# Vision tower: when the q and k weights are loaded, rounded and split in the opening of the kernel

## The chip, the cores and the metric

The kernel runs on one NeuronCore of one Trainium2 chip. The metric is the device time of one execution in microseconds (us); lower is better. Times inside the kernel are given in us from the start of the profiled span.

## What is computed

The reference is a patch tokenizer at three patch sizes, one layer of attention with relative positions, and one feed-forward layer. 32 images of 64x64x3 give 1 + 64 + 16 + 4 = 85 tokens of 192 numbers each.

```python
h = concat(cls_tok, patches8 @ W0 + b0, patches16 @ W1 + b1, patches32 @ W2 + b2)   # (32, 85, 192)
# attention on layernorm(h), 8 heads, keys of 64, values of 96
content = einsum('bhtk,bhsk->bhts', q * K**-0.5 + r_w_bias, k)
rel     = relative_shift(einsum('bhtk,rhk->bhtr', q * K**-0.5 + r_r_bias, pos_emb @ Wrk))
h = h + softmax(content + rel) @ v @ Wo + bo
h = h + gelu(layernorm(h) @ Win.T + bin) @ Wout
```

## The kernel before, in words

Every engine has an instruction stream of its own, and semaphores tie the streams together. The 32 images go through the layer in eight quads of four images (340 tokens, three tiles of up to 114). The opening, up to the first quad's attention, is what the change touches.

**Tokenizer.** TOK_TILES lists 21 tiles: two "fine" ones (8x8 patches of two images each), four "mid", one "large" (index LARGE = 6), then fourteen more fine ones. TensorE forms a tile (line 766) in one of six PSUM banks, so tile i waits for the add of tile i - 6. VectorE adds the bias (add_bias, line 1193) and counts `tok_add`. ScalarE's queue writes the first seven tiles to a scratch tensor in HBM (lines 1150 and 1158; the mid and large ones are the "coarse" writes). SyncE's queue (SP) writes the fourteen later ones (line 584). When the coarse writes, the first fine writes and the class tokens have landed, ScalarE's queue reads the first quad back (`h_in`, line 1166).

**Layer norm of quad 0.** VectorE does statistics (line 1217) and aggregation (1204) in norm1 part 0, placed before the add of tile 18 (FIRST_ROWS). GpSimd makes the reciprocal deviation (lines 666, 668). VectorE normalises into `xn` after the last add (line 1210), and counts `ln1_step` to 9. TensorE transposes `xn` (line 784), ScalarE rounds the result (`x_hi`, `x_b`, line 1026) and VectorE makes what is left over (`x_lo` and the second half of `x_b`, line 1227).

**Weights in two parts.** The wide weight matrix has 192 rows: w_a holds rows 0 to 127, w_b the other 64, twice. Its columns are in three groups, WIDE_GROUPS: q and k (1024 columns, group 0), v (768, group 1) and the feed-forward's (768, group 2). For each group ScalarE rounds the raw weights to the fp32r format (`w_hi`, `w_bhi`; round_weights, lines 1125 and 1126) and GpSimd subtracts the rounded from the raw (`w_lo`, `w_blo`; split, line 650), counting `w_split`. The q, k products (line 799) begin once `w_split` is 2; the v products (line 813) once it is 4. The raw q, k weights of w_b lie in the buffer of `q_sb`.

**The order of the loads.** SP issues at the start: w0, w1, the pixels and large weights 1 and 3, early fine pixels, the q, k weights (both parts, line 496 and 497), the late fine pixels, w_rk, windows, rr_bias, rw_bias, ident, b_o. Late pixels are read from tile 12 on. ScalarE's queue issues the rest. v and feed-forward weights are loaded by SP after its fine writes and after quad 0's `h_in` (lines 585 to 587).

**Relative bias.** VectorE computes `bias_cols` = rr_bias - rw_bias (line 1345) before the add of tile 8 (LARGE + 2); it waits there for both biases. TensorE's windowed_keys (line 731) comes ahead of tile 18, ScalarE copies its result into `p_sb` (line 1169), and bias_bands (line 825) comes behind tile 20. ScalarE's stream runs: coarse writes, round_weights(0), wait for the writes, `h_in` loads, `p_sb` copies, x_hi, then the q, k evacuations (line 1039) with round_weights(1) behind product 3 and round_weights(2) behind product 7. GpSimd's stream runs: split(0), reciprocal deviation of quad 0, wait for `ln1_step` 9, split(1), that of quad 1, split(2).

**After the opening** TensorE's products follow a plan by quad and slot; each engine walks the same plan.

Of the kernel before, what the change touches and what calls it, by code (L numbers as in the profile page):

```python
# [273 lines left out]
def build(nc, ins, out):  # L274
    with ExitStack() as ctx:
# [6 lines left out]
        def sem(name):  # L282
# [77 lines left out]
        w_a_raw = arena_o[:, 0:WCOLS]  # L360
# [33 lines left out]
        ld = {n: sem("ld_" + n) for n in (  # L394
            "w0", "fine0", "fine", "late", "pix0", "pix1", "pix2", "pix3", "w1", "w20", "w21", "w22", "w23", "btok", "qk", "v", "rk", "rwb",
            "o", "in", "bin", "out", "const")}
# [45 lines left out]
        def w_b_raw(c0, c1):  # L442
            return w_b_first[:, c0:c1] if c1 <= WV else w_b_late[:, c0 - WV:c1 - WV]
# [50 lines left out]
        def _(sp):  # L494
# [18 lines left out]
            sp.dma_start(pix_early_rows, ins["pix_early"]).then_inc(ld["fine"], 16)  # L513
            load_weights("qk", WQ, WV)
            sp.dma_start(pix_late_rows, ins["pix_late"]).then_inc(ld["late"], 16)
            sp.dma_start(w_rk, ins["w_rk"]).then_inc(ld["rk"], 16)
            sp.dma_start(windows, ins["windows"]).then_inc(ld["rk"], 16)
            sp.dma_start(rr_bias[:, :], ins["rr_bias"]).then_inc(ld["rwb"], 16)
            sp.dma_start(rw_bias[:, :], ins["rw_bias"]).then_inc(ld["rwb"], 16)
            sp.dma_start(ident[:, :], ins["ident"]).then_inc(ld["const"], 16)  # L520
# [114 lines left out]
        def _(pool):  # L635
# [7 lines left out]

            def split(group):

                c0, c1 = WIDE_GROUPS[group]
                for part, (raw, hi, lo) in enumerate(((w_a_raw[:, c0:c1], w_hi, w_lo),
                                                      (w_b_raw(c0, c1), w_bhi, w_blo))):
                    pool.wait_ge(w_hi_done, 2 * group + part + 1)
                    nc.gpsimd.tensor_tensor(lo[:, c0:c1], raw, hi[:, c0:c1].bitcast(F32),  # L650
                                            ALU.subtract).then_inc(w_split, 1)
# [53 lines left out]

            split(0)
            work["norm1"](0, 0, 0)
            pool.wait_ge(ln1_step, 9)
            split(1)
            work["norm1"](1, 1, 0)  # L710
# [311 lines left out]
        def _(act):  # L1022
# [98 lines left out]

            def round_weights(group):
                c0, c1 = WIDE_GROUPS[group]
                act.wait_ge(ld[("qk", "v", "in")[group]], 32)
                nc.scalar.copy(w_hi[:, c0:c1], w_a_raw[:, c0:c1]).then_inc(w_hi_done, 1)
                nc.scalar.copy(w_bhi[:, c0:c1], w_b_raw(c0, c1)).then_inc(w_hi_done, 1)

# [31 lines left out]

            round_weights(0)  # L1160
            act.wait_ge(coarse_wr, COARSE_WRITES * 16)
# [3 lines left out]
            for j, (t0, rows) in enumerate(TILES):  # L1165
                act.dma_start(h_in[0:rows, 0, j, :], h_rows[t0:t0 + rows, :]).then_inc(h_ld[0], 16)
            for pair in range(2):
                act.wait_ge(p_mm, pair + 1)
                nc.scalar.copy(p_sb[:, 2 * pair:2 * pair + 2, RPAD:], (pt_ps, s_ps[1])[pair][:, 0:2 * RWIN].rearrange(
                    "p (h w) -> p h w", h=2)).then_inc(p_done, 1)  # L1170
# [3 lines left out]
            for kind, q, n in PROLOGUE:  # L1174
                if kind in work:
                    work[kind](q, q, n)
                if (kind, n) == ("qk", 3):
                    round_weights(1)
                if (kind, n) == ("qk", 7):
                    round_weights(2)  # L1180
            act.wait_ge(ld["bin"], 16)
# [4 lines left out]
        def _(dve):  # L1186
# [155 lines left out]
            for i in range(len(TOK_TILES)):  # L1342
                if i == LARGE + 2:
                    dve.wait_ge(ld["rwb"], 32)
# [81 lines left out]
```

## Time and profile before

| what | value |
|---|---|
| median of the runs (2) | 407.04 us (406.28 to 407.8) |
| the profiled execution, its own time | 408.06 us |
| its span | 406.0 us |
| outside the span | 2.06 us |
| TensorE busy with matmuls | 387.4 us, 95% of the span |
| TensorE loading weights | 354.0 us, 87% |
| VectorE busy | 259.0 us, 64% |
| ScalarE busy | 176.0 us, 43% |
| GpSimd busy | 91.9 us, 23% |
| granted TensorE clock | 1.00 over the whole span |

Engine names in rows: PE is TensorE, PEld its weight loads, DVE VectorE, ACT ScalarE, POOL GpSimd, SP SyncE. A q behind a name (SPq, ACTq) is the engine's sequencer issuing a DMA: the time there is that of the issue, not of the transfer. In a timeline row the numbers are start and length, and the bracket holds the idle time of the engine ahead of it and what ended it. Rows that merge several instructions give one span for them and a count x.

### The profile page before, as it was taken

The numbers are of one execution on the slowest core, as the hardware profiler recorded it, in microseconds if no ns is written. First come the engines' busy times: TensorE is split into PE (matmuls) and PEld (weight loads), VectorE is DVE, ScalarE is ACT, GpSimd is POOL, SyncE is SP. The second block draws the span as 40 slices with busy tenths as digits, with TensorE's granted clock in tenths as the row PEclk, the third lists the DMA queues.
The fourth block names the chain that finished last, engine by engine and source line by source line (L and its number), as shares of the span: only waits on it lengthen the run. The fifth ranks groups of instructions, "written<-read, shape, count | busy, mean of one in ns | idle before, by whom it ended". The sixth has DMA issues, their size and how long they took to land.

```text
span 406.0 us, 15482 instructions
## 1 busy us (share of the span) xinstructions
PE 387.4 (95%) x6558; PEld 354.0 (87%) x6558; DVE 259.0 (64%) x678; ACT 176.0 (43%) x356; POOL 91.9 (23%) x125
## 2 busy tenths in 40 slices
PE   8979999999999999999999998999999998999997
PEld 5977898879889999999999898999999997888877
DVE  1136558886948674977669574767588675774631
ACT  0031555533652348333743366244733465238341
POOL 3032452310512022312221031202231121121300
PEclk9999999999999999999999999999999999999999
DMA  8965585762453143423343144314442234320000
GB/s 303 380 179 167 181 196 146 195 159 57 108 127 89 26 126 92 98 64 87 98 114 82 34 119 102 100 27 117 103 97 64 57 79 115 88 64 11 10 19 27
DMA packets 43700, 43.72 MB, mean 108 GB/s; under 512 B 27040, under 2 KB 35568, under 8 KB 43536
## 3 DMA queue, kind: packets, MB, share of 16 engines
q1 hardware_dynamic: 41312, 39.30, 37.0%
q10 hardware_dynamic: 2288, 3.41, 2.4%
q8 instruction: 52, 0.85, 0.9%
q14 instruction: 16, 0.13, 0.1%
q0 software_dynamic: 32, 0.02, 0.0%
HBM read 20.11 MB, written 14.27 MB: 85 GB/s over the span
## 4 chain that ended last, share of the span: by engine, by line
PE 79%; DMA 6%; DVE 6%; issue 3%; SPq 2%; ACT 1%; POOL 1%; POOLq 0%; DVEq 0%; ACTq 0%
PE work_ps L799 11%; PE work_ps L912 11%; PE work_ps L813 11%; PE work_ps L948 10%; PE work_ps L973 10%; PE ot_ps L897 7%; PE work_ps L825 6%; DMA rw_bias<-in_rw_bias 5%; PE s_ps L866 5%; PE pt_ps L879 5%; DMA arena_v<-in_w_b 1%; PE work_ps L933 1%; PE work_ps L766 1%; PE work_ps L784 1%; DVE smax L1265 1%
## 5 line engine op out<-in xcount | busy, mean ns | idle before, releaser
L683 POOL TENSOR_TENSOR arena_p<-arena_p,precip 85x340 f32<-85x340 f32 x64 | 48.1, 752 | 217.3 <-DVE precip L1278 217.3
L1276 DVE TENSOR_REDUCE psums<-arena_p 85x4 f32<-85x340 f32 x64 | 31.5, 492 | 43.0 <-ACT arena_p L1057 42.8
L1057 ACT ACTIVATE arena_p<-shifted 85x340 f32<-85x340 f32 x64 | 30.4, 485 | 61.2 <-DVE shifted L1267 61.1
L912 PE MATMUL work_ps<-w_o,arena_o 128*114 128x192 f32 (+1 forms) x280 | 50.2, 328 | 1.7 <-issue 1.0
L1244 DVE TENSOR_TENSOR arena_r<-work_ps,rel_bias 85x464 f32<-85x464 f32 x64 | 37.7, 629 | 18.2 <-PE work_ps L825 18.1
L973 PE MATMUL work_ps<-w_out,hid 128*114 128x192 f32 (+1 forms) x276 | 49.0, 329 | 0.1
L912 PEld LDWEIGHTS work_ps<-w_o,arena_o 128*114 128x114 f32 (+1 forms) x280 | 44.7, 178 | 2.8 <-issue 2.7
L1066 ACT COPY arena_p<-pt_ps 85x340 f32<-85x340 f32 x64 | 27.9, 436 | 42.2 <-PE pt_ps L879 42.0
L973 PEld LDWEIGHTS work_ps<-w_out,hid 128*114 128x114 f32 (+1 forms) x276 | 44.0, 178 | 1.3 <-issue 1.1
L897 PE MATMUL ot_ps<-arena_p,arena_v 85*32 85x85 f32 x1536 | 35.3, 238 | 0.9 <-issue 0.9
L897 PEld LDWEIGHTS ot_ps<-arena_p,arena_v 85*32 85x32 f32 x1536 | 28.9, 109 | 8.0 <-issue 5.3
L1267 DVE TENSOR_TENSOR shifted<-st_sb,smax 85x340 f32<-85x340 f32 x64 | 33.8, 529 | 2.2
L825 PE MATMUL work_ps<-p_sb,q_sb 64*32 64x116 f32 (+1 forms) x1536 | 32.0, 262 | 1.6 <-DVE y_sb L1311 0.8
L879 PE MATMUL pt_ps<-ident,arena_p 85*85 85x85 f32 x256 | 31.3, 244 | 0.8 <-POOL arena_p L683 0.7
L1265 DVE TENSOR_REDUCE smax<-st_sb 85x4 f32<-85x340 f32 x64 | 31.5, 492 | 0.3
L879 PEld LDWEIGHTS pt_ps<-ident,arena_p 85*85 85x85 f32 x256 | 27.5, 154 | 4.6 <-POOL arena_p L683 1.5
L1085 ACT ACTIVATE hid<-work_ps,b_in 128x340 f32<-128x340 f32 x48 | 26.2, 545 | 11.9 <-PE work_ps L948 11.7
L866 PE MATMUL s_ps<-k_sb,q_sb 64*32 64x85 f32 (+1 forms) x1536 | 27.0, 235 | 3.2 <-issue 2.4
L1048 ACT COPY v_tiles<-work_ps 114x384 f32<-114x384 f32 (+1 forms) x48 | 22.0, 474 | 17.7 <-PE work_ps L813 16.9
L1257 DVE TENSOR_TENSOR st_sb<-s_ps,arena_r 85x340 f32<-85x340 f32 x64 | 29.6, 503 | 0.0
L1039 ACT ACTIVATE q_sb<-work_ps,rw_bias 128x340 f32<-128x340 f32 x32 | 17.3, 544 | 28.2 <-PE work_ps L799 28.2
L825 PEld LDWEIGHTS work_ps<-p_sb,q_sb 64*32 64x32 f32 (+1 forms) x1536 | 24.3, 103 | 5.8 <-issue 1.3
(125 smaller groups left out, 753.3 us busy)
## 6 DMA issues: line engine op xcount, KB each, us to landing
r_scratch<-arena_r SPq DMA_DIRECT2D x64, 116.0 KB
arena_r<-r_scratch SPq DMA_DIRECT2D x32, 212.5 KB
arena_v<-v_tiles SPq DMA_DIRECT2D x16, 240.0 KB
arena_v<-v_tiles SPq DMA_DIRECT2D x16, 144.0 KB
r_scratch<-arena_r SPq DMA_DIRECT2D x32, 58.0 KB
out_h<-y_sb SPq DMA_DIRECT2D x16, 85.5 KB
h_scratch<-arena_p SPq DMA_DIRECT2D x14, 96.0 KB, 2.1
h_in<-h_scratch SPq DMA_DIRECT2D x14, 85.5 KB
```

The costliest lines, as they stand in the source:

```text
L683: nc.gpsimd.tensor_tensor(probn[:, buf], prob[:, buf], precip[:, buf].unsqueeze(2).to_broadcast([T, HH, T]), ALU.mult).then_inc(probn_done, 1)
L799: last = nc.tensor.matmul(bank[:, 0:NT], w[:, c:c + 128], x[:, :], start=(p == 0), stop=(p == len(passes_of) - 1))
L813: last = nc.tensor.matmul(bank[0:rows, 0:HH * VD], x[:, tok], w[:, c:c + HH * VD], start=(i == 0), stop=(i == len(passes_of) - 1))
L825: last = nc.tensor.matmul(banks[half][t0:t0 + n, w:w + RW], columns(rows, hh, t0, n), p_sb[rows, hh, at:at + RW], start=True, stop=True)
L866: last = nc.tensor.matmul(s_ps[half][t0:t0 + n, hh * T:(hh + 1) * T], q_sb[p:p + KD, par, hh, first:first + n], k_sb[p:p + KD, par, hh, to ...
L879: last = nc.tensor.transpose(pt_ps[0:T, hh * T:(hh + 1) * T], probn[:, buf, hh, :], ident[0:T, 0:T])
L897: last = nc.tensor.matmul(ot_ps[row:row + 32, c * T:(c + 1) * T], v_sb[0:T, par, img, 2 * hh + half, v0:v0 + 32], pt_sb[:, buf, hh, :], st ...
L912: last = nc.tensor.matmul(bank[0:rows, 0:D], ot_sb[:, c, t0:t0 + rows], w_o[:, c, :], start=(c == 0), stop=(c == OC - 1))
L948: last = nc.tensor.matmul(bank[:, 0:NT], w[:, c:c + 128], x[:, :], start=(i == 0), stop=(i == len(passes_of) - 1))
L973: last = nc.tensor.matmul(bank[0:rows, 0:D], hid[:, m, t0:t0 + rows], w_out[:, m, :], start=(m == 0), stop=(m == MH - 1))
L1244: nc.vector.tensor_tensor(raw_sb[0:T, n % RAW_RING, :, half, :], ps[0:T, 0:HH * RW].rearrange("p (h w) -> p h w", h=HH), rel_bias[0:T, hal ...
L1265: nc.vector.reduce_max(smax[:, half], st_sb[:, half], AX.X).then_inc(max_done, 1)
```

## The change

Four edits, all in the opening:

- SP issues rr_bias and rw_bias right behind the early pixels, where the q, k weights stood. The q, k weights are now issued after a wait for `tok_add` of 7 (the add of the large tile), ahead of ident, b_o and the fine writes; their two parts count on semaphores of their own (`qk`, `qkb`).
- VectorE computes `bias_cols` before the add of tile 6 and not of tile 8.
- ScalarE rounds the q, k weights after it has issued the `h_in` loads, and waits for each part by itself. The v weights are rounded in two pieces, behind q, k products 2 and 4, where both were behind product 3.
- GpSimd splits only w_a of group 0 ahead of quad 0's reciprocal deviation; w_b of group 0 follows once quad 0 is normalised (`ln1_step` 9).

```diff
@@ block.sync
             sp.dma_start(pix_early_rows, ins["pix_early"]).then_inc(ld["fine"], 16)
-            load_weights("qk", WQ, WV)
+            sp.dma_start(rr_bias[:, :], ins["rr_bias"]).then_inc(ld["rwb"], 16)
+            sp.dma_start(rw_bias[:, :], ins["rw_bias"]).then_inc(ld["rwb"], 16)
             sp.dma_start(pix_late_rows, ins["pix_late"]).then_inc(ld["late"], 16)
             sp.dma_start(w_rk, ins["w_rk"]).then_inc(ld["rk"], 16)
             sp.dma_start(windows, ins["windows"]).then_inc(ld["rk"], 16)
-            sp.dma_start(rr_bias[:, :], ins["rr_bias"]).then_inc(ld["rwb"], 16)
-            sp.dma_start(rw_bias[:, :], ins["rw_bias"]).then_inc(ld["rwb"], 16)
+            sp.wait_ge(tok_add, LARGE + 1)
+            sp.dma_start(w_a_raw[:, WQ:WV], ins["w_a"][:, WQ:WV]).then_inc(ld["qk"], 16)
+            sp.dma_start(w_b_raw(WQ, WV), ins["w_b"][:, WQ:WV]).then_inc(ld["qkb"], 16)
@@ block.gpsimd
-            def split(group):
+            def split(group, parts=(0, 1)):
 ...
-            split(0)
+            split(0, (0,))
             work["norm1"](0, 0, 0)
             pool.wait_ge(ln1_step, 9)
+            split(0, (1,))
             split(1)
@@ block.scalar
-            def round_weights(group):
+            def round_weights(group, part):
                 c0, c1 = WIDE_GROUPS[group]
-                act.wait_ge(ld[("qk", "v", "in")[group]], 32)
-                nc.scalar.copy(w_hi[:, c0:c1], w_a_raw[:, c0:c1]).then_inc(w_hi_done, 1)
-                nc.scalar.copy(w_bhi[:, c0:c1], w_b_raw(c0, c1)).then_inc(w_hi_done, 1)
+                if group == 0:
+                    act.wait_ge(ld[("qk", "qkb")[part]], 16)
+                else:
+                    act.wait_ge(ld[("v", "in")[group - 1]], 32)
+                if part == 0:
+                    nc.scalar.copy(w_hi[:, c0:c1], w_a_raw[:, c0:c1]).then_inc(w_hi_done, 1)
+                else:
+                    nc.scalar.copy(w_bhi[:, c0:c1], w_b_raw(c0, c1)).then_inc(w_hi_done, 1)
@@
-            round_weights(0)
             act.wait_ge(coarse_wr, COARSE_WRITES * 16)
 ...
                 act.dma_start(h_in[0:rows, 0, j, :], h_rows[t0:t0 + rows, :]).then_inc(h_ld[0], 16)
+            round_weights(0, 0)
+            round_weights(0, 1)
@@
-                if (kind, n) == ("qk", 3):
-                    round_weights(1)
+                if (kind, n) == ("qk", 2):
+                    round_weights(1, 0)
+                if (kind, n) == ("qk", 4):
+                    round_weights(1, 1)
                 if (kind, n) == ("qk", 7):
-                    round_weights(2)
+                    round_weights(2, 0)
+                    round_weights(2, 1)
@@ block.vector
             for i in range(len(TOK_TILES)):
-                if i == LARGE + 2:
+                if i == LARGE:
                     dve.wait_ge(ld["rwb"], 32)
```

## Rows read from the trace of the kernel before

**Rows 1.** The page: shares by engine of the chain that ended last.

```profile
PE 79%; DMA 6%; DVE 6%; issue 3%; SPq 2%; ACT 1%; POOL 1%; POOLq 0%; DVEq 0%; ACTq 0%
```

**Rows 2.** That chain in order of time, first 50 us: start, length, what.

```profile
6.92 20.97 DMA rw_bias<-in_rw_bias
27.91 1.60 DVE bias_cols L1345
...
38.77 5.15 DMA arena_v<-in_w_b
...
43.94 0.84 ACT w_hi L1125
...
46.75 1.80 POOL w_blo L650
...
48.59 5.62 PE work_ps L813 x30
```

**Rows 3.** Timeline of TensorE in the opening.

```profile
26.07 1.57 PE L766 MATMUL work_ps<-k_sb,arena_r 96*128 96x192 f32 x8
29.84 1.57 PE L766 MATMUL work_ps<-k_sb,arena_r 96*128 96x192 f32 x8 [2.19 <-DVE arena_p L1193]
...
36.12 0.29 PE L825 MATMUL pt_ps<-p_sb,bias_cols 64*32 64x116 f32 x3
...
38.71 0.40 PE L799 MATMUL work_ps<-x_hi,w_hi 128*128 128x340 f32 x1 [0.33 <-ACT x_hi L1026]
...
40.18 0.32 PE L799 MATMUL work_ps<-x_hi,w_hi 128*128 128x340 f32 x1
...
46.53 1.91 PE L825 MATMUL work_ps<-p_sb,q_sb 64*32 64x116 f32 x96 [0.76 <-ACT q_sb L1039]
```

**Rows 4.** Timeline of GpSimd and VectorE in the opening.

```profile
23.00 0.36 DVE L1193 TENSOR_TENSOR arena_p<-work_ps,rel_bias 128x192 f32<-128x192 f32 x1 [7.44 <-PE work_ps L766]
...
27.02 2.35 POOL L650 TENSOR_TENSOR w_lo<-arena_o,w_hi 128x1024 fp32r<-128x1024 f32 x1 [22.29 <-ACT w_hi L1125]
...
29.33 2.40 POOL L650 TENSOR_TENSOR w_blo<-q_sb,w_bhi 128x1024 fp32r<-128x1024 f32 x1
29.44 0.61 DVE L1193 TENSOR_TENSOR arena_p<-work_ps,rel_bias 128x192 f32<-128x192 f32 x2
...
33.02 0.87 DVE L1217 BATCH_NORM_STATS2 ln_stats<-h_in 114x6 f32<-114x192 f32 x3
...
34.31 0.19 POOL L666 TENSOR_TENSOR ln_rstd<-ln_mv,eps 128x3 f32<-128x3 f32 x1 [2.58 <-DVE ln_mv L1204]
34.59 0.88 POOL L668 TENSOR_TENSOR ln_rstd<-ln_rstd,neg_half 128x3 f32<-128x3 f32 x1
...
36.50 0.95 DVE L1210 TENSOR_SCALAR xn<-h_in,ln_mv,ln_rstd 114x192 f32<-114x192 f32 x3
```

**Rows 5.** Timeline of ScalarE and its DMA issues in the opening.

```profile
23.39 1.17 ACTq L1158 DMA_DIRECT2D h_scratch<-arena_p  x2
24.60 1.28 ACT L1125 ACT_TABLE_LOAD   x1 [24.60 <-DVE arena_p L1193]
25.89 1.04 ACT L1125 CAST w_hi<-arena_o 128x1024 fp32r<-128x1024 f32 x1
...
28.91 1.20 ACTq L1166 DMA_DIRECT2D h_in<-h_scratch  x3
...
34.08 0.44 ACT L1169 COPY p_sb<-s_ps 128x338 f32<-128x338 f32 x1
```

**Rows 6.** Timeline of SyncE's DMA issues, the fine writes.

```profile
24.04 14.05 SPq L584 DMA_DIRECT2D h_scratch<-arena_p  x14
```

**Rows 7.** DMA issues: KB each, us to landing; first two of 0 to 60, then 24 to 26.

```profile
h_scratch<-arena_p SPq DMA_DIRECT2D x14, 96.0 KB, 2.1
arena_r<-in_pix_late SPq DMA_DIRECT2D x1, 864.0 KB, 21.0
...
h_scratch<-arena_p ACTq DMA_DIRECT2D x1, 48.0 KB, 5.0
```

More of the change, by code:

```diff
@@ L394, in build @@
         ld = {n: sem("ld_" + n) for n in (
-            "w0", "fine0", "fine", "late", "pix0", "pix1", "pix2", "pix3", "w1", "w20", "w21", "w22", "w23", "btok", "qk", "v", "rk", "rwb",
+            "w0", "fine0", "fine", "late", "pix0", "pix1", "pix2", "pix3", "w1", "w20", "w21", "w22", "w23", "btok", "qk", "qkb", "v", "rk", "rwb",
             "o", "in", "bin", "out", "const")}
@@ L642, in _ @@
             nc.gpsimd.memset(h1[:, :, :], 0.0).then_inc(cleared, 1)
-            def split(group):
+            def split(group, parts=(0, 1)):
                 c0, c1 = WIDE_GROUPS[group]
-                for part, (raw, hi, lo) in enumerate(((w_a_raw[:, c0:c1], w_hi, w_lo),
-                                                      (w_b_raw(c0, c1), w_bhi, w_blo))):
+                for part in parts:
+                    raw, hi, lo = ((w_a_raw[:, c0:c1], w_hi, w_lo), (w_b_raw(c0, c1), w_bhi, w_blo))[part]
                     pool.wait_ge(w_hi_done, 2 * group + part + 1)
```

## The prediction

> **What bounds the kernel now.** I read the chain that ended last first. 79% of it is TensorE [rows 1], and from 50 us on it is nearly all matmuls back to back: nothing in this change touches that part, so whatever the change gives or takes is a shift of everything behind the opening. Next I read the same chain in order of time, up to the first v products at 48.59 [rows 2]. It holds one foreign piece at the front, the load of rw_bias, issued at 6.92 and landed at 27.89, then bias_cols on VectorE, 1.60 us. The timeline of TensorE then gives the stalls that can be removed [rows 3]: 2.19 us ahead of 29.84, where tile 14 waits for a bank because VectorE stood at bias_cols and not at its adds; 0.76 us ahead of 46.53, where the relative products wait for the last q evacuation, which on ScalarE stood behind the rounding of the v weights (begun at 43.94 [rows 2]); and 0.15 us ahead of 48.59, the v weights' second split, which ended at 46.75 + 1.80 = 48.55 [rows 2]. Between the first q, k product at 38.71 and the second at 40.18 lie 1.47 us; a product that waits for nothing takes 0.78 us by the timeline (five matmuls at 0.155), so 0.69 us of that is waiting for x_lo and x_b. TensorE can give at most 2.19 + 0.69 + 0.76 + 0.15 = 3.79 us here, and the change adds one new wait against it.
>
> **Biases earlier, bias_cols ahead of the large tile's add.** The biases now queue right behind the early pixels and ahead of the late ones. VectorE stands idle for 7.44 us, up to 23.00, in the large tile's products [rows 4], so it has time for bias_cols there as long as the biases land before 22.4; late pixels issued only 0.5 us or so later, behind 1 MB of weights, landed at 5.05 + 21.0 = 26.05 [rows 7], and 1 MB of weights is no longer ahead of either. I cost it at nothing. If they landed later than 22.4 it would cost microsecond for microsecond, up to the 2.19 us that it cost before. The stall of 2.19 us goes, and all of TensorE up to bias_bands moves up by 2.2: bias_bands from 36.12 to 33.9, the last add's end to 34.4, and the normalise could start at 34.3 and end at 35.25 (before: 36.50 + 0.95 = 37.45 [rows 4]). Late pixels move up in the queue too, and stay ahead of tile 12 at 26.07 [rows 3].
>
> The 1.60 us of bias_cols also has an owner: it began at 27.91 inside w_lo's split on GpSimd (27.02 to 29.37) and ended 0.14 us behind it [rows 2, 4], while adds that read PSUM ran at 0.3 us each inside the next split [rows 4]. The Trainium skill (SBUF — State Buffer, Who interferes with whom) says that VectorE and GpSimd share one pair of ports under an exclusive lock; in its section on the two sides of SBUF it names VectorE operations with two SBUF inputs among those that take it. By that rule bias_cols alone would be a fraction of 1.60 us, and GpSimd has nothing to do at its new place; by the row alone it is 1.60 us. Both fit into the idle 7.44 us. The rule bears on a chance instead: the new split of w_b runs beside x_lo and x_b, which read PSUM and one SBUF operand, and by it they would not be held, as the adds are not.
>
> **q, k weights behind the large add.** SP passes its wait at about 23.4 (the large tile's add, 23.00 + 0.36), issues the weights at 23.45 and 23.9, ident and b_o behind them, and its first fine write at 25.25 instead of 24.04 [rows 6]. 14 writes at 0.6 us end at 34.0 at the earliest, and the last waits for the last add at 34.4; so the v weights are issued from 35.0, w_b at 35.6 (before: 38.77 [rows 2]). The nearest row for landing is that one, 5.15 us for 384 KB behind another 384 KB. For 512 KB I take between 4.5 and 6.9 us (that row times 512/384): w_a lands about 28.2, w_b about 30.
>
> **Rounding behind the h_in loads: the new chain.** ScalarE now must wait for the coarse writes first. Call their landing C. Then come, in order and from rows: three issues 1.20, the table load 1.28 (it sits at the first ScalarE computation, and used to be hidden at 24.60), rounding of w_a with its hand-over 1.13 (25.89 to 27.02) [rows 5]; split of w_a 2.35; reciprocal deviation 0.19 and 0.88 with gaps 1.20; normalise 1.00 [rows 4]. The sum is C + 8.16. The other branch, h_in landing at most 4.11 behind C (28.91 to 33.02), statistics to aggregate 1.25, then 1.20 and 1.00, gives at most C + 7.56. So the normalise ends at the later of 35.25 and C + 8.16, and the point where the new chain begins to cost is C = 27.1.
>
> What is C? Before it was 23.94 + 5.0 = 28.9 [rows 7], the same instant at which the h_in issue starts [rows 5]. A write of the same kind in a quiet queue lands in 2.1 us [rows 7], which would make C 26.0; the upper end is the coarse write landing only with both weight loads, 23.9 + 6.9 = 30.8. Before, the last coarse write had the late pixels, w_rk, the biases, ident, b_o and older coarse writes around it; now it has the 1 MB of weights, issued at the same moment. I take 3.75 us, C = 27.7, between the two rows. The normalise then ends at 35.86, 1.6 us earlier than before.
>
> The Trainium skill (DMA: Bandwidth & Descriptors, Queues, rings and completion order) speaks against this: a completion increment lands only after every earlier write of the same DMA engine, across its queues. By it the coarse writes wait for weight packets that started ahead of them. What that does here is the second rival; that C was 5.0 us and not 2.1 in a full queue fits it but doesn't prove it.
>
> **Behind the normalise.** GpSimd splits w_b, 2.40 us [rows 4], from 35.9 to 38.3, and TensorE starts the q, k products at 38.4 rather than 38.71. By then x_lo and x_b (1.9 us behind the transposes before) are done, so product 1 starts at 39.2 and not 40.18: 0.98 us gained. This is the added wait; queued behind it on TensorE is everything. TensorE stands about 1.6 us there; it stood 2.19 us before and the granted clock stayed 1.00, so I count no clock loss. The p_sb copies behind the roundings end near 33.2 (30.2 + 2 x 1.04 + 2 x 0.44), ahead of bias_bands at 33.9; w_b may land up to 31.7 before that costs.
>
> v weights land at 35.6 + 5.15 = 40.8. Product 2 ends at 40.9, its evacuation at 41.5, first v rounding 42.35, product 4's evacuation 42.95, second rounding 43.8, product 6's evacuation 44.6; product 7 ends at 44.8. The wait of 0.76 us is gone. GpSimd's v splits run to 46.1, the relative products (1.91 us [rows 3]) to 46.7, so the 0.15 goes as well. v products start at 46.7 instead of 48.59.
>
> **Sum.** 0.98 + 0.76 + 0.15 = 1.89, less a few hundredths for hand-overs: 1.85 us. Against the profiled execution's 408.06 that is 406.2. That execution lies 1.02 above the median of 407.04, and a new median is compared with medians: 405.2 us.
>
> **Rivals.**
> *Full gain.* The coarse writes land by 27.1, as the 2.1 us row suggests. The normalise ends at 35.25 and the gain is 2.5 us: 404.5. For it: after 26 us few bytes are left in the queue before, and the late pixels are out of the way sooner. Against: 1 MB starts just then.
> *Coarse writes held by the weights (the other side).* Place: ScalarE's wait ahead of the h_in loads. Price: one for one behind 27.1. At C = 28.9, as before, the gain is 0.65 us (406.4); from C = 29.6 the kernel is slower than before; at the upper end, 30.8, by 1.2 us: 408.2. For it: table load, rounding and split now all stand behind C, where before they were over at 31.7. Against: small packets get turns in a shared queue.
> *Split against x_lo.* If the w_b split locks out x_lo and x_b, both follow at 38.3 and end 1.0 us later; product 0 waits some 0.6 of it: gain 1.25, 405.8. Against: the adds at 29.44.
> *The gain is hidden anyway.* The later stages would have absorbed the delay: 407.0. Against: from 48.59 on TensorE waits for little, and quad 1's loads come earlier as well.
>
> **How the numbers follow.** Forecast with C between 27.2 and 28.3 (405.2, own range 404.7 to 405.9): 0.42. Full gain: 0.20. C between 28.3 and 29.6, 406.4: 0.16. C beyond 29.6, slower: 0.10. Split against x_lo: 0.07. Hidden: 0.05. Medians here move by 0.7 either way (406.28 to 407.8), which widens the ends: 403.7 to 407.5 leaves out the slower half of the second rival and the far tail of the first. A measurement of this kernel can tell about 2% (8.1 us) from no change, and no case here reaches it: faster 0.02, same 0.96, slower 0.02.
>
> **What would show it.** In the changed profile: no stall near 27.6 and bias_cols short and ahead of the large add; h_in issue near 27.7; table load behind it; first split near 31.3; first q, k product near 38.4 with GpSimd's w_blo as its releaser; no wait on q_sb ahead of the relative products; v products near 46.7. An h_in issue behind 29, or a stall ahead of bias_bands, would make the forecast wrong.

## The result and the profile after

The changed kernel takes 410.4 us (median of 11 runs, 409.41 to 412.92). The ratio to the kernel before is 1.0113, 95% interval 1.0073 to 1.0153: about 1.1% slower, where 0.5% faster was forecast. Beside the other kernels on another chip it was 1.0089 (1.0048 to 1.0129). The profiled execution took 414.27 us, span 412.2, mean granted clock 0.983. In some kernels, the one before among them, some runs lie over 1.5% above the fastest, mostly at a lower granted clock, and every ratio here leaves them out; with all runs counted the medians of the measurement on the other chip are 412.86 against 409.84 us, and those of the kernel before against itself 410.6 against 409.84.

First the chain that ended last, in order of time (start, length, what), against [rows 2].

```profile
24.74 0.52 ACTq L1166
25.26 0.03 issue
25.29 5.39 DMA h_scratch<-arena_p
30.68 0.02 issue
30.70 0.53 ACTq L1173
...
31.99 1.28 ACT L1132
33.27 0.01 issue
33.28 1.05 ACT w_hi L1132
34.34 0.07 issue
34.41 2.36 POOL w_lo L652
...
37.00 0.89 POOL ln_rstd L670
37.89 0.03 issue
37.92 0.97 DVE xn L1222 x3
38.89 0.07 issue
38.96 2.35 POOL w_blo L652
41.31 0.04 issue
41.35 8.25 PE work_ps L802 x40
```

The load of rw_bias has left the chain. In its place stands one write of tokens, the last coarse one, 5.39 us from its issue (25.29) to its landing at 30.68. Behind it come, without a gap, exactly the steps that the prediction had listed: h_in issue, table load, rounding, first split, reciprocal deviation, normalise, second split, q, k products. From the h_in issue (30.70) to the end of the normalise (38.88) are 8.18 us; the prediction's sum was 8.16.

Second, TensorE's timeline, against [rows 3].

```profile
36.01 0.29 PE L828 MATMUL pt_ps<-p_sb,bias_cols 64*32 64x116 f32 x3 [1.06 <-ACT p_sb L1178]
...
39.02 1.37 PE L787 MATMUL work_ps<-ident,xn 114*128 114x114 f32 x6 [2.00 <-DVE xn L1222]
...
41.35 0.65 PE L802 MATMUL work_ps<-x_hi,w_hi 128*128 128x340 f32 x1 [0.96 <-POOL w_blo L652]
...
49.55 1.91 PE L828 MATMUL work_ps<-p_sb,q_sb 64*32 64x116 f32 x96
```

The waits ahead of tile 14 and ahead of the relative products are gone. Three new ones stand between 34.95 and 41.35, 4.0 us in sum. Look also at the lengths: the first q, k matmul takes 0.65 us where it took 0.40. The windows of one microsecond show why (granted clock is the third number from the end):

```profile
37.00:38.00 1.00, 0.02 (x3) 0.00 (x0) 0.08 (x1) 0.00 (x0) 0.88 (x1) 1.00 0.30 98
38.00:39.00 1.00, 0.00 (x0) 0.01 (x1) 0.88 (x3) 0.00 (x0) 0.04 (x1) 0.68 0.37 123
39.00:40.00 1.00, 0.98 (x6) 0.96 (x6) 0.00 (x0) 0.14 (x1) 1.00 (x1) 0.50 0.97 148
...
44.00:45.00 1.00, 1.00 (x5) 1.00 (x5) 0.41 (x1) 0.00 (x0) 0.00 (x0) 0.50 0.89 315
45.00:46.00 1.00, 1.00 (x8) 1.00 (x7) 0.11 (x1) 0.28 (x1) 0.00 (x0) 0.91 0.49 144
```

From 38.3 to 45.1 the granted clock is 0.50, the lower of the two levels (1.2 of 2.4 GHz). Of the eight q, k products two and a half run there.

Third, VectorE: bias_cols, the large tile's add and the statistics, against [rows 4], then SyncE's issue of w_b and two DMA landings (KB, us to landing; the first from the opening, the second from 24 to 26 us), against [rows 7].

```profile
19.51 0.29 DVE L1357 TENSOR_TENSOR bias_cols<-rr_bias,rw_bias 128x128 f32<-128x128 f32 x1 [2.60 <-DMA rw_bias<-in_rw_bias]
...
24.35 0.36 DVE L1205 TENSOR_TENSOR arena_p<-work_ps,rel_bias 128x192 f32<-128x192 f32 x1 [4.55 <-PE work_ps L769]
...
34.93 0.88 DVE L1229 BATCH_NORM_STATS2 ln_stats<-h_in 114x6 f32<-114x192 f32 x3 [3.07 <-DMA h_in<-h_scratch]
```

```profile
25.13 0.43 SPq L521 DMA_DIRECT2D q_sb<-in_w_b  x1
```

```profile
q_sb<-in_w_b SPq DMA_DIRECT2D x1, 512.0 KB, 5.4
...
h_scratch<-arena_p ACTq DMA_DIRECT2D x2, 48.0 KB, 4.7
```

bias_cols takes 0.29 us and not 1.60. w_b was issued at 25.13, so it landed at 30.53; the coarse write followed it by 0.15 us.

One caution for every comparison below. The large tile's add starts at 24.35 here and at 23.00 in the first trace of before [rows 4], although nothing ahead of it differs. In this execution TensorE's first tiles ran slowly a little longer (the first eight matmuls took 2.69 us from 5.16, against 1.47 from 4.83). It moves by up to 1.4 us between executions of one kernel (24.39 and 23.03 with the biases alone). So the places in the opening are counted from the start of that add, which the first column of numbers gives in us from the start of the span:

| kernel | large add | h_in issue | normalise ends | 1st q, k product | v products | ratio to before |
|---|---|---|---|---|---|---|
| before | 23.00 | 5.91 | 14.45 | 15.71 | 25.59 | 1 |
| before, 2nd trace | 23.76 | 4.29 | 11.90 | 13.15 | 23.99 | 0.9934 (0.9873-0.9995) |
| before, 3rd trace | 23.77 | 5.08 | 20.28 | 21.62 | 30.53 | one run |
| changed | 24.35 | 6.35 | 14.53 | 17.00 | 27.05 | 1.0113 (1.0073-1.0153) |
| changed, 2nd trace | 24.23 | 6.24 | 14.53 | 17.01 | 27.00 | 1.0089 (1.0048-1.0129) |
| biases alone | 24.39 | 3.67 | 11.86 | 13.11 | 21.98 | 0.9935 (0.9895-0.9974) |
| biases alone, again | 23.03 | 5.02 | 12.97 | 14.23 | 23.09 | 0.9960 (0.9928-0.9992) |
| changed, table load early | 23.37 | 6.23 | 14.24 | 16.72 | 26.39 | 1.0072 (1.0030-1.0114) |
| changed, TensorE kept busy | 22.95 | 6.20 | 14.53 | 17.01 | 25.36 | 1.0048 (1.0012-1.0085) |
| the same again | 23.36 | 6.38 | 14.53 | 17.01 | 25.28 | 1.0049 (1.0002-1.0096) |
| changed, weights not waiting | 23.22 | 4.46 | 12.66 | 15.14 | 23.41 | 0.9963 (0.9926-1.0000) |
| that, rounding first | 23.13 | 4.56 | 12.60 | 15.08 | 23.35 | 0.9996 (0.9924-1.0068) |
| that, splits first | 24.27 | 3.52 | 11.86 | 13.12 | 21.98 | 0.9980 (0.9930-1.0029) |
| changed, w_b not waiting | 22.97 | 4.85 | 13.24 | 15.72 | 25.58 | 1.0055 (0.9993-1.0117) |
| late split alone | 23.05 | 5.82 | 14.44 | 16.93 | 25.71 | 1.0079 (1.0013-1.0144) |
| late split alone, again | 23.43 | 4.38 | 11.99 | 14.47 | 22.74 | 0.9979 (0.9930-1.0029) |
| v weights in pieces alone | 24.43 | 4.20 | 12.29 | 13.54 | 22.41 | 0.9964 (0.9922-1.0005) |

The kernel before measured against itself gave 0.9934 with an interval that leaves out 1. Single ratios closer together than about 0.7% order nothing here; the places in the traces do, if two things are kept apart. In the five traces with both weights held back (the changed kernel twice, the early table load, TensorE kept busy twice), the h_in issue follows the add, by 6.20 to 6.38 us. In the eleven traces with neither held back it does not: b_o is there the last load of the opening, and h_in is issued 0.3 to 0.5 us behind the landing of b_o, at 27.7 to 28.9 from the start of the span, whether the add starts at 23.0 or at 24.4. In the first trace of before b_o was issued at 8.86 and took 19.6 us, so it landed at 28.46, and h_in was issued at 28.91:

```profile
8.86 2.43 SPq L521 DMA_DIRECT2D b_o<-in_b_o  x1
```

```profile
b_o<-in_b_o SPq DMA_DIRECT2D x1, 96.0 KB, 19.6
```

Those eleven compare better by the place from the start of the span (the sum of two columns): the v products come at 48.59, 47.75 and 54.30 in before, at 46.37 and 46.12 with the biases alone, and at 46.63, 46.48 and 46.25 in the three kernels whose weights don't wait. In the changed kernel they come at 51.40 and 51.23.

### The profile page after: what moved, and what is told of

Read it like the earlier page. It is cut to its first block, busy times and chain, and to the rows that moved or that the text cites. A ratio compares the mean times of both kernels' runs of the same rounds, so it can differ in the third digit from the quotient of the medians.

```text
span 412.2 us, 15482 instructions
## 1 busy us (share of the span) xinstructions
PE 393.4 (95%) x6558; PEld 360.5 (87%) x6558; DVE 258.3 (63%) x678; ACT 175.9 (43%) x356; POOL 91.8 (22%) x125
## 4 chain that ended last, share of the span: by engine, by line
PE 84%; DVE 7%; issue 3%; ACT 2%; POOL 1%; DMA 1%; ACTq 0%; POOLq 0%; DVEq 0%
PE work_ps L802 13%; PE work_ps L915 11%; PE work_ps L816 10%; PE work_ps L951 9%; PE work_ps L976 9%; PE ot_ps L900 7%; PE work_ps L828 7%; PE s_ps L869 5%; PE pt_ps L882 5%; PE work_ps L769 3%; DMA h_scratch<-arena_p 1%; PE pt_ps L726 1%; PE work_ps L936 1%; DVE arena_r L1256 1%; PE work_ps L787 1%
## 5 line engine op out<-in xcount | busy, mean ns | idle before, releaser
L1060 ACT ACTIVATE arena_p<-shifted 85x340 f32<-85x340 f32 x64 | 30.4, 485 | 62.5 <-DVE shifted L1279 62.4
L915 PE MATMUL work_ps<-w_o,arena_o 128*114 128x192 f32 (+1 forms) x280 | 51.9, 336 | 1.4 <-issue 0.7
L915 PEld LDWEIGHTS work_ps<-w_o,arena_o 128*114 128x114 f32 (+1 forms) x280 | 46.3, 183 | 2.7 <-issue 2.6
L869 PEld LDWEIGHTS s_ps<-k_sb,q_sb 64*32 64x32 f32 (+1 forms) x1536 | 22.6, 104 | 7.2 <-issue 7.0
```

The source lines that it names most:

```text
L869: last = nc.tensor.matmul(s_ps[half][t0:t0 + n, hh * T:(hh + 1) * T], q_sb[p:p + KD, par, hh, first:first + n], k_sb[p:p + KD, par, hh, to ...
L915: last = nc.tensor.matmul(bank[0:rows, 0:D], ot_sb[:, c, t0:t0 + rows], w_o[:, c, :], start=(c == 0), stop=(c == OC - 1))
```

## The experiments

**e1_bias_only.** Two of the edits alone, on the kernel before.

```diff
+            sp.dma_start(rr_bias[:, :], ins["rr_bias"]).then_inc(ld["rwb"], 16)
+            sp.dma_start(rw_bias[:, :], ins["rw_bias"]).then_inc(ld["rwb"], 16)
             load_weights("qk", WQ, WV)
...
-            sp.dma_start(rr_bias[:, :], ins["rr_bias"]).then_inc(ld["rwb"], 16)
-            sp.dma_start(rw_bias[:, :], ins["rw_bias"]).then_inc(ld["rwb"], 16)
...
-                if i == LARGE + 2:
+                if i == LARGE:
```

> The kernel before with two of the edits alone: the biases loaded ahead of the q, k weights and bias_cols put before the large tile's add. Weights, roundings and splits stay as before. Theory A (the gain of these two is real, and the loss of the changed kernel comes from the moved weights, roundings and the second split): the stall of 2.2 us ahead of tile 14 is gone; the first q, k product then stands 1.0 to 2.0 us nearer to the large tile's add than before (15.7 us behind it before), limited by the h_in loads; no stretch at half clock behind it, since TensorE's idle time shrinks; ratio to before 0.994 to 0.998. Rival B (removing the stall is itself what goes wrong, for instance because the idle time only moves to the normalise and the clock falls there): first q, k product no earlier than 15.7 us behind the large add, or a stretch at granted clock 0.5 between 30 and 46 us; ratio 1.00 to 1.01.

Measured: ratio 0.9935. The stall is gone, the first q, k product comes 13.1 us behind the large add, 2.6 nearer than in the first trace of before (more than expected), and the clock stays at 1.00 in the opening. h_in is issued 3.67 us behind the add. Much of the 2.6 is the late add of this execution (24.39): from the start of the span the product comes at 37.50 and not at 38.71, 1.2 us sooner. The loss is in the other edits.

**e2_table_early.** On the changed kernel, ahead of the coarse writes:

```diff
             load_large(2)
+            act.wait_ge(y_out, 16)
+            nc.scalar.copy(warm[:, :], neg_half[0:1, 0:2])
```

> The changed kernel with one tiny ScalarE copy ahead of the coarse writes, so that the table load (1.28 us) comes early and not behind the h_in loads. Theory A (the new chain is landing of the coarse writes, issue, table load, rounding, split, reciprocal deviation, normalise): the normalise ends 1.28 us nearer to the h_in issue (8.2 us in the changed kernel, 6.9 to 7.6 here, the lower end only if the h_in landing allows it), TensorE's idle time shrinks by as much; 1 to 2 us faster than the changed kernel. Rival (the h_in landing sets it): the distance stays within 0.4 us of 8.2 and the time that of the changed kernel, ratio 1.011.

Measured: from the h_in issue to the end of the normalise 8.01 us, 0.17 less than in the changed kernel. The rival came true: with the table load out of the way the statistics wait for h_in (start 34.15, 4.55 us behind its issue), and that branch is as long. The prediction had given it at most 7.56 us, from a h_in landing of 4.11; here and in the changed kernel (4.23) it lands later. The ratio of 1.0072 lies below the changed kernel's; the interval doesn't tell them apart. The half clock is there again, but for 3.4 us (39.8 to 43.2) and not 6.8, and the v products come 0.66 us sooner, of which the first product accounts for 0.28.

**e3_keep_pe.** On the changed kernel, products of idle data in the idle stretches. They add work whose results nothing reads.

```diff
...
+            pe.wait_ge(tok_add, 17)
+            keep_streaming(1, s_ps[0])
             pe.wait_ge(p_done, 2)
             bias_bands()
+            keep_streaming(2, s_ps[0])
...
             xt(0, 0, 0)
+            keep_streaming(1, s_ps[0])
             pe.wait_ge(w_split, 2)
```

> The changed kernel with four 128x512 products of idle data on TensorE in the three new idle stretches (one behind the last token tile, two behind bias_bands, one behind the transposes); their results are not used. Theory C (a good part of the loss is the granted clock of 0.5 from 38.3 to 45.1 us, which followed 3 us of idle in 4): the granted clock stays 1.00 over the opening, the eight q, k products take 6.3 us and not 8.2, and the kernel is 2 to 3.5 us faster than the changed one, ratio to before 1.002 to 1.006. Rival (the clock falls for another reason or the loss is all in the waits): clock 0.5 there again or the time within 1 us of the changed kernel's, ratio 1.009 to 1.013.

Measured: ratio 1.0048. The normalise and the first product stand where they stood (14.53, 17.01), and the v products come 1.7 us sooner. TensorE's windows in this kernel, over the stretch in which the changed one was at 0.50:

```profile
36.00:38.00 2.00, 1.90 (x8) 0.79 (x7) 0.96 (x3) 0.00 (x0) 0.93 (x2) 1.00 0.45 148
38.00:40.00 2.00, 1.32 (x8) 0.49 (x5) 1.25 (x3) 0.78 (x2) 1.91 (x1) 1.00 0.90 232
40.00:42.00 2.00, 2.00 (x13) 2.00 (x14) 1.11 (x3) 0.55 (x1) 0.00 (x0) 1.00 1.07 390
```

So the clock is a part of the loss and not the whole: 1.7 us by the places, 0.4 to 0.65% by the ratios (1.6 to 2.6 us), whose intervals overlap with the changed kernel's.

**e4_weights_no_wait.** The changed kernel without one line.

```diff
             sp.dma_start(windows, ins["windows"]).then_inc(ld["rk"], 16)
-            sp.wait_ge(tok_add, LARGE + 1)
             sp.dma_start(w_a_raw[:, WQ:WV], ins["w_a"][:, WQ:WV]).then_inc(ld["qk"], 16)
```

> The changed kernel without the wait for the large tile's add ahead of the q, k weight loads: they follow the windows in the queue at once. All else, ScalarE's order too, as changed. Theory D (the coarse writes land late because 1 MB of weights is issued at the same moment): the h_in issue comes 4.0 to 5.9 us behind the large tile's add (before 5.9, changed 6.35), and the kernel is 0.5 to 2 us faster than the changed one. Rival (the landing of the coarse writes is set by something else, their own queue or the fine writes): 5.9 to 6.6 us again and no gain over the changed kernel.

Measured: ratio 0.9963, 1.3 to 1.5% below the changed kernel, more than the 0.5 to 2 us expected. ScalarE's order, the splits and the pieces are all as changed; only the load doesn't wait. The h_in issue and the first product in this kernel:

```profile
27.68 1.28 ACTq L1172 DMA_DIRECT2D h_in<-h_scratch  x3
...
38.36 0.43 PE L801 MATMUL work_ps<-x_hi,w_hi 128*128 128x340 f32 x1 [1.56 <-POOL w_blo L651]
```

The issue comes 4.46 us behind the add and not 6.35. The last coarse write now lands some 3.5 us behind the start of its issue. That is near the 3.75 which the prediction had taken for the kernel with the waiting weights, but it is no constant: it ends with the landing of b_o (27.3), and in other executions with early weights it took from 2.6 us (e6) to 4.05 (the biases alone, again). The end of the normalise, 8.20 us behind the h_in issue, obeys the same sum as before. TensorE still waits 1.56 us for w_blo, and the clock doesn't fall. This single wait is the cause that tips the result: with it come both the later landing and the half clock.

**e5_round_first.** e4 with ScalarE's order as in the kernel before.

```diff
+            round_weights(0, 0)
+            round_weights(0, 1)
             act.wait_ge(coarse_wr, COARSE_WRITES * 16)
...
-            round_weights(0, 0)
-            round_weights(0, 1)
```

> e4 (weights loaded without the wait) with the two roundings of the q, k weights put back ahead of ScalarE's wait for the coarse writes, as in the kernel before; the second split stays behind the normalise. Theory A (table load, rounding and first split behind the h_in issue delay the normalise, and the late second split holds the first product): the normalise ends 6.9 to 7.6 us behind the h_in issue (8.2 in the changed kernel), the first q, k product still waits 1.5 us for w_blo and stands 2.5 us behind the normalise; gain over e4 0.3 to 0.8 us. Rival (the h_in landing alone sets the normalise): the distance from the h_in issue stays at 8.1 to 8.3 us, no gain over e4.

Measured: the normalise ends 8.04 us behind the issue, 12.60 behind the add (e4: 12.66). The rival's case, as in e2: the h_in landing (4.58 us behind the issue) sets it. The gain over e4 that theory A gave isn't there. Rounding behind the h_in loads costs next to nothing once the weights are there.

**e6_split_first.** e5 with both splits ahead.

```diff
-            split(0, (0,))
+            split(0)
...
-            split(0, (1,))
```

> e5 with both splits of group 0 back ahead of the reciprocal deviation. What is left of the change: biases early, bias_cols early, weights behind the windows in the queue without a wait, v weights rounded in two pieces. Theory A: no wait for w_blo; first q, k product 1.3 us behind the normalise and the second 1.5 us behind the first; gain over e5 0.3 to 0.8 us; ratio to before 0.990 to 0.996, the same as the biases alone (0.9935). Rival (a late split is cheaper, as it lets the reciprocal deviation go first): slower than e5 by 0.5 us or more, because w_blo's split ends behind the statistics.

Measured: no wait for w_blo, first product 1.26 us behind the normalise (e5: 2.48), and 1.47 more to the second (e5: 0.88). From the normalise on the places are those of the first trace with the biases alone to 0.01 us, two executions with nearly the same add (24.27 and 24.39); the second trace of that kernel differs by 1.1 us. From the start of the span the v products come 0.23 us sooner than in e5. The time is the same within spread: 0.9980 against 0.9996, above the 0.990 to 0.996 expected.

**e9_wb_ahead.** The changed kernel with w_b ahead of the wait and w_a behind it.

```diff
+            sp.dma_start(w_b_raw(WQ, WV), ins["w_b"][:, WQ:WV]).then_inc(ld["qkb"], 16)
             sp.wait_ge(tok_add, LARGE + 1)
             sp.dma_start(w_a_raw[:, WQ:WV], ins["w_a"][:, WQ:WV]).then_inc(ld["qk"], 16)
-            sp.dma_start(w_b_raw(WQ, WV), ins["w_b"][:, WQ:WV]).then_inc(ld["qkb"], 16)
```

> The changed kernel with only w_b of the q, k weights issued ahead of the wait; w_a stays behind it, at the same moment as the last two coarse writes. Theory D (the last coarse write's completion comes in only behind the weight loads issued around it; in three kernels the h_in issue followed the landing of w_b by 0.15 to 0.22 us): the h_in issue now follows w_a's landing, 4.6 to 5.2 us behind the large tile's add instead of 6.2 to 6.35. Rival (the amount of traffic, fine writes, ident and b_o included, sets the landing): 5.8 us or more. Time 1 to 3 us below the changed kernel by theory D, part of it from the clock.

Measured: h_in issue 4.85 us behind the add, within what theory D gave. Its rows (ScalarE's issue; SP's issue of w_a; w_a's landing):

```profile
27.82 1.45 ACTq L1173 DMA_DIRECT2D h_in<-h_scratch  x3
```

```profile
23.36 0.35 SPq L521 DMA_DIRECT2D arena_o<-in_w_a  x1
```

```profile
arena_o<-in_w_a SPq DMA_DIRECT2D x1, 512.0 KB, 3.9
```

w_a lands at 27.3 and ident, which SyncE issued at 23.75, ahead of the last coarse write (23.91), at 27.45; the coarse writes' completion follows by 0.5 and 0.35 us. The rival, 5.8 us or more, is out. How much w_a alone holds up is not shown: from the start of the span the issue at 27.82 is as early as in the three kernels without the wait (27.68 to 27.79).

This trace tells more of the clock. TensorE stands 1.84 us ahead of the transposes and 1.56 behind them, against 1.26 and 1.56 in e4, and here the clock falls:

```profile
39.00:40.00 1.00, 1.00 (x5) 1.00 (x4) 0.69 (x2) 0.00 (x0) 0.00 (x0) 0.50 1.00 393
...
41.00:42.00 1.00, 1.00 (x5) 1.00 (x4) 0.29 (x1) 0.00 (x0) 0.00 (x0) 0.50 0.87 316
```

It is at 0.50 for 3.4 us. From the start of the span the first product comes 0.33 us later than in e4 and the v products 1.92 later, so most of what this kernel lost in its opening against e4 is the clock. The ratio, 1.0055, has an interval down to 0.9993.

**e8_late_split_only.** The GpSimd edit alone, on the kernel before.

```diff
...
-            split(0)
+            split(0, (0,))
             work["norm1"](0, 0, 0)
             pool.wait_ge(ln1_step, 9)
+            split(0, (1,))
             split(1)
```

> The kernel before with the GpSimd edit alone: the split of w_b of group 0 behind quad 0's normalise. Theory A: first q, k product 2.5 us behind the end of the normalise (1.26 before) with a wait on w_blo, but without the waits on x_lo and x_b afterwards, so the second product is only 0.5 us later than before; ratio 1.000 to 1.003 if the clock stays. Rival (the longer idle stretch makes the clock fall, so this edit alone gives most of the loss): a stretch at granted clock 0.5 in the opening in most executions, mean clock below 0.99, ratio 1.006 or more.

Measured: 1.0079, but the places say otherwise: first product 2.49 us behind the normalise, v products 0.1 us later than in the first trace of before. **r5_late_split_again** repeats it:

> The kernel before with the late second split alone, a second time. If the edit alone costs, the ratio is again 1.004 or more; if the first result (1.0079, interval from 1.0013) was spread, it comes out between 0.997 and 1.003, as the v products' place (0.1 us later than before in the first trace) says.

Measured: 0.9979. The first result didn't repeat, and neither trace has a half clock in the opening, so the rival isn't borne out. The edit costs 1.2 us at the first product and gives back 0.6 at the second, when the clock holds.

**e10_v_halves_only.** The kernel before with its v rounding in two pieces.

```diff
...
-                if (kind, n) == ("qk", 3):
-                    round_weights(1)
+                if (kind, n) == ("qk", 2):
+                    round_weights(1, (0,))
+                if (kind, n) == ("qk", 4):
+                    round_weights(1, (1,))
```

> The kernel before with the rounding of the v weights in two pieces (behind products 2 and 4) and nothing else. The v weights land at 43.9 us in the kernel before, in product 6, so the first piece waits in ScalarE's stream behind product 2 and holds the evacuations of products 4 and 6. Theory: no gain; the relative products start 23.5 to 24.0 us behind the large tile's add (23.5 before), since the evacuation of product 6 still stands behind both pieces; ratio 0.998 to 1.003. Rival (the pieces remove the wait of 0.76 us by themselves): relative products at 22.8.

Measured: inconclusive. The relative products start 20.56 us behind the add, far from either guess, as quad 0's normalise came early here as in the second trace of before. They start 7.02 us behind the first q, k product, without a wait. But both traces of the biases alone, with the rounding in one, show 7.02 as well, and three traces of before 7.82, 8.80 and 7.02. Whether the wait is there hangs on when the v weights land.

**r1_before_again, r6_before_third, r2_after_again, r3_bias_only_again, r4_keep_pe_again.** Repeats of kernels above, with nothing else edited.

> The kernel before, unchanged, for a second trace. Two executions at full clock should have the same times up to the v products (within 0.3 us from the large tile's add on); if the idle times with no releaser in sight behind 50 us (4.2 us in the first trace, 7.8 us with the late split alone) differ by 2 us or more between two traces of this one kernel, they are spread from execution to execution and no effect of an edit. Ratio 1.00.

> The kernel before, a third trace: does VectorE's stand at bias_cols stop TensorE (2.19 us in the first trace, nothing in the second)? By the two traces so far the stall is there when the large tile's add comes early (23.0 us from the start) and the biases at 27.9, and not when the add comes at 23.8 and the biases land ahead of it.

> The changed kernel, unchanged, for a second trace and beside the others on one chip. Theory: h_in issue 6.2 to 6.4 us behind the large tile's add, normalise end 14.4 to 14.6, first q, k product 17.0; a stretch at half clock in the opening again; ratio 1.007 to 1.013. If the unexplained idle time behind 50 us is a matter of the execution alone, it lies anywhere between 3 and 8 us.

> The biases and bias_cols early, nothing else, a second time and with more rounds. First q, k product 13.1 us behind the large tile's add as in the first trace, no stretch at half clock in the opening in most executions, ratio to before 0.990 to 0.997.

> The changed kernel with idle-data products in TensorE's idle stretches, a second time. Theory: v products 25.4 us behind the large tile's add and no half clock in the opening; the time then lies 2.5 to 3 us below the changed kernel's and 1.5 to 2.5 above that of the kernel before, the latter from the later normalise. If it comes out at or below the kernel before, the clock was the whole of the loss.

The changed kernel repeats the end of the normalise and the first product to 0.01 us (the h_in issue to 0.11), and has the half clock again. TensorE kept busy repeats too, without a half clock in the opening; its ratio is 0.4% (1.6 us) below the changed kernel's, less than the 2.5 to 3 us expected. The biases alone came out at 14.23 us to the first product where 13.1 was expected: the add came early (23.03), and h_in was issued at 28.05 from the start as in the first trace (28.06). The kernel before does not repeat. bias_cols and the first split in its second trace:

```profile
27.27 0.29 DVE L1345 TENSOR_TENSOR bias_cols<-rr_bias,rw_bias 128x128 f32<-128x128 f32 x1 [2.50 <-DMA rw_bias<-in_rw_bias]
27.77 2.36 POOL L650 TENSOR_TENSOR w_lo<-arena_o,w_hi 128x1024 fp32r<-128x1024 f32 x1 [23.04 <-ACT w_hi L1125]
```

and in its third, with TensorE's stall and the windows behind it:

```profile
27.80 2.34 POOL L650 TENSOR_TENSOR w_lo<-arena_o,w_hi 128x1024 fp32r<-128x1024 f32 x1 [23.07 <-ACT w_hi L1125]
27.85 2.44 DVE L1345 TENSOR_TENSOR bias_cols<-rr_bias,rw_bias 128x128 f32<-128x128 f32 x1 [3.06 <-DMA rw_bias<-in_rw_bias]
```

```profile
30.61 2.93 PE L766 MATMUL work_ps<-k_sb,arena_r 96*128 96x192 f32 x8 [2.32 <-DVE arena_p L1193]
```

```profile
34.00:38.00 4.00, 4.00 (x14) 3.56 (x13) 1.81 (x9) 0.44 (x1) 0.20 (x2) 0.50 0.45 149
38.00:42.00 4.00, 4.00 (x14) 3.64 (x13) 0.71 (x2) 0.44 (x2) 0.87 (x1) 0.50 0.05 15
```

In the second trace the biases land half a microsecond ahead of the split; bias_cols takes 0.29 us and the six banks absorb VectorE's wait. In the third it starts 0.05 us behind the split and is held until 0.15 us behind its end; TensorE stalls for 2.32 us, and the clock is at half for 13.6 us, from 30.4 to 44.0. The six traces of kernels in which this part is unchanged show the stall three times (before twice, late split alone once, where it was 2.30 us and the clock stayed at 1.00). It is a race between a landing at 27.0 to 27.9 and a split that starts at 27.0 to 28.5. My last guess on it, that the place of the large add decides, fell with the third trace (add at 23.77, and stalled).

## Why the prediction was wrong, point by point

- *Biases earlier, bias_cols cheap and hidden.* Right, and so was the reading by the Trainium skill (SBUF — State Buffer, Who interferes with whom) that an exclusive lock and not the operation had made it 1.60 us: 0.29 us at its new place, and in before 0.29 or 1.60 and 2.44, as the split has or hasn't begun. What was wrong is the base: 2.19 us was read from one execution, and the stall is there in about half of the traces. The change could give less on average than I counted.
- *The chain behind C, "C + 8.16".* Right to 0.02 us (8.18). The other branch was sized too short: "at most C + 7.56", but h_in landed 4.2 to 4.6 us behind its issue and not 4.1, so it ends at 8.0 (e2, e5).
- *"I take 3.75 us, C = 27.7".* This is the step that failed. The last coarse write landed 5.4 us behind the start of its issue, 0.15 us behind w_b, which was issued beside it. Five traces of kernels that hold both weights back show h_in issued 0.15 to 0.25 us behind w_b's landing; without the wait the write took 3.5 us (e4), with w_a alone behind the wait 3.9 (e9). The 3.75 was taken between two rows, 2.1 and 5.0, and the 5.0 was no price of a full queue: that write too landed just behind a load, b_o, which came in at 28.5. The weights had been priced as something that adds to a crowded queue; they set the landing. The Trainium skill's rule (DMA: Bandwidth & Descriptors, Queues, rings and completion order), that a completion lands only behind earlier writes of the same DMA engine, across queues, was the second rival, with its mechanism in the right place. The runs agree with it; they don't show the single engines. Counted from the large add, the normalise ended at 14.53 and not at 12.86 (35.86 - 23.00), 1.67 us late. That rival was not a full account either: h_in issued 6.35 us behind the add is C = 29.35 in the prediction's times, for which its price gives a gain of 0.2 us. A loss takes the next step as well.
- *"It stood 2.19 us before and the granted clock stayed 1.00, so I count no clock loss."* The second step that failed. TensorE stood idle three times in 6.4 us (1.06, 2.00, 0.96), and in the second of these stretches the clock went to half, for 6.8 us. None of the 22 timed executions of the changed kernel has a mean granted clock of 0.999 or more; 40 of 103 of the kernel before have, 7 of 10 without the wait (e4), 8 of 20 with the idle-data products. These means cover the whole execution, late stretches included. The products from the first one to the v products took 10.05 us and not 8.3 (38.4 to 46.7): 1.7 us, which went when TensorE was kept busy. One idle stretch that did no harm in one trace is no licence for others: the same stall of before was followed by a half clock in its third trace. The late normalise and the clock are not two separate accidents: idle stretches of 1.84 and 1.56 us around the transposes (e9) were followed by a half clock, 1.26 and 1.56 (e4) were not. Together the two steps make up the v products' place, 27.05 behind the add where 23.7 was forecast (46.7 - 23.0).
- *Late second split.* Right: the products start 2.47 us behind the normalise (2.5), and the waits on x_lo and x_b are gone (0.88 to the second product at full clock). No lock-out of x_lo: it takes 0.51 us beside the split.
- *v weights.* The wait of 0.76 us is gone and the v products follow the relative ones at once. How much of that is owed to the pieces stays open (e10).

**The sum.** By the ratios, the changed kernel loses 1.1% (0.9% on the other chip), 3.7 to 4.6 us. Of that the v products' place behind the add shows 1.5 us against the first trace of before and 3.1 against the second (the third, with its half clock, was later than the changed kernel); where the rest lies isn't shown. 0.4 to 0.65% of it goes when the clock is held up (e3). Between the kernel with the clock held up (e3) and the one whose weights don't wait (e4) lie 0.85%, which is more than what was left of the loss: in the places it is 1.95 us at the v products (25.36 against 23.41). All other edits together, without the wait, are worth 0 to 0.4% (e4, e5, e6), which the control (0.9934 for before against itself) doesn't let me call a gain; from the start of the span the v products come 2.0 us sooner than in the first trace of before and 1.1 than in the second. The biases alone have the lowest ratios of what was edited (0.9935 and 0.9960), no lower than the control: the race is out, the first product doesn't wait for w_blo, and the v products come 0.3 to 0.5 us sooner than in e4.

**What stays open.** Behind the v products the spans of one kernel differ by 0.3 to 4.2 us between traces (before 357.4, 359.6 and 355.4; changed 360.8 and 359.3; late split alone 360.5 and 360.8). Two things come and go there: idle stretches of TensorE inside one block of products for which the profile names no releaser (up to 3.1 us at one place, with the biases alone), and further stretches at half clock (6.8 us from 349 in the first trace of the changed kernel, 3.4 us from 93 in its second, 3.4 us from 71 in the second of before). What decides them wasn't found.

## What to carry to other kernels

A load that is held back to relieve a queue is a new neighbour for whatever is issued at that moment. Ask which small write's completion stands on the path there; here one megabyte held up one write of 48 KB, behind which the whole chain up to the q, k products stood. Before a stall in one profile is priced, look at a second and third trace of the same kernel: if a landing and another engine's start lie within a microsecond, the stall is a chance and not a constant, and taking it out is worth doing for that alone.

## What was not expected of the hardware

- The granted clock fell in the second of three short idle stretches (1.06, 2.00 and 0.96 us, with a microsecond of work between the first two) and came back 6.8 us later; where bias_cols stood in its way, one of 2.19 us (before) and one of 2.30 (late split alone) left it at 1.00, and during one of 2.32 (before, third trace) it fell for 13.6 us.
- What waited for the last coarse write, 48 KB to HBM, went on 0.1 to 0.5 us behind the landing of the last load that the other queue had issued ahead of that write (b_o, ident in e9, or w_b), in all seventeen traces; the write took from 2.6 to 5.4 us.
- A VectorE operation with two SBUF inputs took 0.29 us, or 1.60 to 2.44 us when it began inside a GpSimd split.
- The first tiles run slowly for a time that differs by execution, which moves the whole opening by up to 1.4 us (first eight products 1.47 to 2.72 us long); the granted clock in the profile reads 1.00 there.
